# Queries and keys turned into a bank each, the experts of a token chosen by counting rivals, and four steps moved in a fused attention and expert kernel

## The chip, the cores and the metric

One Trainium2 chip, all 8 cores, one program. Each core takes 4 of the 32 sequences and no data passes between cores. The metric is the device time of the slowest core in microseconds (us). An execution's time is somewhat longer than the span from a core's first to its last instruction; both are given below.

## The reference, cut to what matters

```python
# 1 token selection: the better half (187 of 375) by score, sorted, times sigmoid(score)
scores = einsum('bnf,fo->bn', x, score_proj); top_k(scores, 187)
h = x[top] * sigmoid(scores[top])
# 2 attention over the 187 kept tokens, 8 heads of 8 channels, on layernorm(h)
q, k, v = heads(xn @ qkv_w.T + qkv_b)
attn = (q / |q|) @ (k / |k|).T * scale[head] + bias[head, l - m]
h = h + (softmax(attn) @ v) @ proj_w.T + proj_b
# 3 eight experts, two per token, on layernorm(h)
logits = xn @ Wr + br                       # [token, 8]
top_vals, top_idx = top_k(logits, 2)        # ties: the lower index first
w_full = sum(softmax(top_vals) * one_hot(top_idx))
for e in range(8):
    y += (gelu(xn @ W1[e] + b1[e]) @ W2[e] + b2[e]) * w_full[..., e]
return h + y
```

## The kernel before

The kernel is written by hand with its order spelled out: every engine has one list of calls, runs it strictly in that order, and waits on semaphores. So a call that waits holds everything behind it in its engine's list. A core's 4 sequences are numbered b = 0 to 3. The 187 kept tokens of one are two halves of 94 and 93, each on its own partitions ("tile").

**Per sequence, attention runs so.** DVE makes the reciprocal root lengths of queries and keys (`len_step`, with a logarithm and an exponential on ACT in `len_roots`), for two sequences at a time, and scales the heads (`scale_heads`, L834). ACT writes the 16-bit high parts into `stack` (`high_parts`, L479) and repeats them (`repeated_parts`, L486); POOL writes what the high part left over (`low_parts`, L352), then copies the values into `V` (`values`, L360). PE turns queries and keys with eight small transposes (`transpose_heads`, L1246) into one PSUM bank, `MC`. ACT copies the queries out (`queries_turned`, L492) and half of the keys (`keys_turned`, L500); DVE copies the other half (`transposed_keys`, L849), and waits for the ACT copy of the queries, since both read the one bank. Then PE makes eight blocks of scores (`row_max(b, 0)` to `(b, 7)`, L1265 and L1267, two banks in turn), DVE takes the row maximum of each (`split_max(b, n)`, L856), and PE turns the queries again with their maximum (`queries_less_max(b, g)`, L1275): for g = 0 it waits for the first four maxima of b, for g = 1 for all eight. After that `logits` (L1291, L1295) on PE, `exps` (L512) on ACT, `weigh` (L1310) on PE, and the normalising and projecting steps, with `divide` (L864, L866) and `add_attention` (L873) on DVE and `normed_out` (L526) on ACT.

**The sequences overlap.** PE's list makes the scores of b + 1 between the logits of b. The order around the calls that the change touches is, in each engine's own list:

- PE: ... `row_max(3,2)`, `logits(2,5)`, `normed_outputs(1)`, `row_max(3,3)`, `logits(2,6)`, `project(1)`, `queries_less_max(3,0)`, `logits(2,7)`, `row_max(3,4)` ...
- DVE: `split_max(3,0)`, `divide(1)`, `split_max(3,1)`, `split_max(3,2)`, `split_max(3,3)`, `add_attention(1)`, `split_max(3,4)` ...
- ACT: `exps(2,3)`, `exps(2,4)`, `normed_out(1)`, `exps(2,5)`, `exps(2,6)`, `queries_less_max(3,0)` ...

**Expert weights.** They come by DMA in 32 bits. ACT makes 16-bit high parts (`high_weights`, L565 to L567) after `exps(1,0)`; DVE makes the rests (`low_weights`, L986 and L987) after `split_max(2,1)`, and the rows of biases (`bias_rows`, L993 and L995) after `add_attention(0)`. `low_weights` waits for `high_weights`.

**Experts.** Tokens go through in three chunks (`CHUNKS`: sequences 0 and 1, then 2, then 3). PE makes the router's logits (`route`), DVE picks two of eight (`choose(c, i)`, 16 steps i, two of which issue two instructions): maximum, comparison, a priority against ties, maximum, one-hot, all of it again on what is left, a difference; ACT a tanh of it (`gate_weight`, L553); DVE then two weights, two products and a sum into `wfull`. PE's `first` (L1359) and `second` (L1378 to L1382) are the two layers, ACT's `gelu` (L559) between them. `second(m, part)` puts half a sequence m (0 to 7) into one of three banks; DVE's `weight` (L971) multiplies it by `wfull`; POOL adds the eight experts up for m = 0 to 5 (L372, L375) and DVE (`total`, L980) for m = 6 and 7. The last steps of DVE's list are `choose(2, 13..15)`, `weight(2,0)`, `total(6)`, `weight(2,1)` for half of the experts, `total(7)`.

Of the kernel before, what the change touches and what calls it, by code (L numbers as in the profile page):

```python
# [16 lines left out]
H, D = 8, 8  # L17
# [25 lines left out]
GATES = 16  # L43
# [45 lines left out]
def audio_tower(nc, x, small, weights, row_params, experts, w1_twice, w2_rows, b2_twice, rel_log, out):  # L89
# [7 lines left out]
    with ctx:  # L97
# [6 lines left out]
        def sem(name):  # L104
# [82 lines left out]
        prio_i = sb("prio_i", [HALF, E], i32)  # L187
        prio = sb("prio", [HALF, E])
# [10 lines left out]
        lg2 = sb("lg2", [HALF, 2 * B, E])  # L199
        eq = sb("eq", [HALF, 2 * B, E])  # L200
        oh1 = sb("oh1", [HALF, 2 * B, E])
        oh2 = sb("oh2", [HALF, 2 * B, E])
        top1 = sb("top1", [HALF, 2 * B])
        top2 = sb("top2", [HALF, 2 * B])
        pick = sb("pick", [HALF, 2 * B])
        dif = sb("dif", [HALF, 2 * B])
        th = sb("th", [HALF, 2 * B])
        wa = sb("wa", [HALF, 2 * B])
        wb = sb("wb", [HALF, 2 * B])
# [19 lines left out]
        t1_view = MC.bitcast(f16)[:, 0:4 * LQ].rearrange("p (q g l) -> p q g l", q=2, g=2)  # L229
        tokens_at = (MC, MA)  # L230
# [8 lines left out]
            dist_low ls_min inv_scale prio_done ones_set ident16_done rel_ready sq_done ln_log  # L239
            ln_root len_log len_root norm_log norm_root x_rest gate_exp gate_done experts_ready  # L240
            q_stored k_stored q_loaded k_loaded product0 products score ranks_row rank_done
            onehot_done gathered sel_out qT1_out moment_steps ln_steps xn_done xnT_ready xnT_out
            qkv_ready qkv_out len_steps qn_done stack_hi stack_lo t1_ready t1_out v_done s1_ready
            neg_max t2_ready t2_out s2_ready exp_done pv_done oT_out to_ready on_done onT_ready
            onT_out pr_ready h_done norm_steps xsT_ready xsT_out lg_ready gates0 gates1 gates2
            th_done h_ready gelu_done y_ready y_read y_sum y_out h_copied y_last out_done half_ready
            half_weighed c_small c_weights c_rows m2b_scaled t1_act kT_zero spare""".split()
        S = {n: sem(n) for n in names}
        (c_rel, c_moe, c_moe2, const_pool, const_dve, ones_done, m1c_done, hid_done, dist_ready, dist_rev,
         dist_fwd, dist_low, ls_min, inv_scale, prio_done, ones_set, ident16_done, rel_ready, sq_done,  # L250
         ln_log, ln_root, len_log, len_root, norm_log, norm_root, x_rest, gate_exp, gate_done,
         experts_ready, q_stored, k_stored, q_loaded, k_loaded, product0, products, score, ranks_row,
         rank_done, onehot_done, gathered, sel_out, qT1_out, moment_steps, ln_steps, xn_done, xnT_ready,
         xnT_out, qkv_ready, qkv_out, len_steps, qn_done, stack_hi, stack_lo, t1_ready, t1_out, v_done,
         s1_ready, neg_max, t2_ready, t2_out, s2_ready, exp_done, pv_done, oT_out, to_ready, on_done,
         onT_ready, onT_out, pr_ready, h_done, norm_steps, xsT_ready, xsT_out, lg_ready, gates0, gates1,
         gates2, th_done, h_ready, gelu_done, y_ready, y_read, y_sum, y_out, h_copied, y_last, out_done,
         half_ready, half_weighed, c_small, c_weights, c_rows, m2b_scaled, t1_act, kT_zero, spare) = [S[n] for n in names]
# [57 lines left out]
        def _(pool):  # L316
# [3 lines left out]
            nc.gpsimd.iota(prio_i[:, :], pattern=[[-1, E]], base=E, channel_multiplier=0).then_inc(const_pool, 1)  # L320
# [22 lines left out]

            pool.wait_ge(dist_fwd, 2)
# [19 lines left out]
            for b in range(B):  # L364
                low_parts(b)
                values(b)
# [13 lines left out]
        def _(act):  # L380
# [109 lines left out]
            def queries_turned(b):  # L490
                act.wait_ge(t1_ready, b + 1)
                nc.scalar.activation(qT1[:, b, :, :], t1_view[:, 0, :, :], ACT.Copy).then_inc(qT1_out, 1)  # L492

            def keys_turned(b):
                act.wait_ge(t1_ready, b + 1)
                if b >= 2:
                    act.wait_ge(kT_zero, 2)
                for hh in (2, 3):
                    q = slice(QW * hh, QW * hh + QW)
                    nc.scalar.activation(kT[q, b, :, hh, :], t1_view[q, 1, :, :], ACT.Copy).then_inc(t1_act, 1)  # L500
# [48 lines left out]
            def gate_weight(c):  # L549

                act.wait_ge(gates[c], 13)
                t = chunk_tiles(c)
                nc.scalar.activation(th[:, t], dif[:, t], ACT.Tanh, scale=0.5).then_inc(th_done, 1)  # L553
# [93 lines left out]
            exps(2, 4)  # L647
            normed_out(1)
# [37 lines left out]
        def _(dve):  # L686
# [152 lines left out]

            def transposed_keys(b, hh):  # L840


                dve.wait_ge(qT1_out, b + 1)
# [5 lines left out]
                nc.vector.tensor_copy(kT[q, b, :, hh, :], t1_view[q, 1, :, :]).then_inc(t1_out, 1)  # L849
# [70 lines left out]
            def choose(c, i):  # L920
# [15 lines left out]
                src, top, oh = (lg, top1, oh1) if i < 7 else (lg2, top2, oh2)  # L936
                if i in (1, 7):
                    nc.vector.tensor_reduce(top[:, t].rearrange("p (t o) -> p t o", o=1), src[:, t, :], AX.X,
                                            ALU.max).then_inc(gates[c], 1)
                elif i in (2, 8):  # L940
                    nc.vector.tensor_tensor(eq[:, t, :], src[:, t, :], over_e(top), ALU.is_equal).then_inc(gates[c], 1)
                elif i in (3, 9):
                    nc.vector.tensor_tensor(eq[:, t, :], eq[:, t, :], over_t(prio[:, :]), ALU.mult).then_inc(gates[c], 1)
                elif i in (4, 10):
                    nc.vector.tensor_reduce(pick[:, t].rearrange("p (t o) -> p t o", o=1), eq[:, t, :], AX.X,
                                            ALU.max).then_inc(gates[c], 1)
                elif i in (5, 11):
                    nc.vector.tensor_tensor(oh[:, t, :], eq[:, t, :], over_e(pick), ALU.is_equal).then_inc(gates[c], 1)
                elif i == 6:
                    nc.vector.scalar_tensor_tensor(lg2[:, t, :], oh1[:, t, :], -1e30, lg[:, t, :], ALU.mult,  # L950
                                                   ALU.add).then_inc(gates[c], 1)
                elif i == 12:
                    nc.vector.tensor_tensor(dif[:, t], top1[:, t], top2[:, t], ALU.subtract).then_inc(gates[c], 1)
                elif i == 13:

                    dve.wait_ge(th_done, c + 1)
                    nc.vector.tensor_scalar(wa[:, t], th[:, t], 0.5, 0.5, ALU.mult, ALU.add)
                    nc.vector.tensor_scalar(wb[:, t], th[:, t], -0.5, 0.5, ALU.mult, ALU.add).then_inc(gates[c], 1)
                elif i == 14:
# [92 lines left out]
            for c in range(TC):  # L1052
                place_column(3, c)
# [28 lines left out]
            for n in range(2, 2 + NEWTON):  # L1082
                len_step(1, n)
# [559 lines left out]
```

## Time and profile before

| | us |
|---|---|
| median of 3 runs (105.5 to 105.59) | 105.53 |
| profiled execution, its own time | 105.48 |
| its span, slowest core (0) | 103.8 |
| spans of all cores | 102.4 to 103.8 |

| engine, core 0 | busy us | share of the span |
|---|---|---|
| PE (TensorE) | 91.4 | 88% |
| DVE (VectorE) | 80.0 | 77% |
| ACT (ScalarE) | 58.7 | 57% |
| POOL (GpSimd) | 21.6 | 21% |

A timeline row gives start and duration in us, engine and source line, operation, output and inputs, shapes, how many instructions were merged, and in brackets the idle time before it with what ended it. Matmul ends are modelled and successive instructions overlap a little in the records, so the spacing from start to start is used where several follow one another. The chain that ended last is cut off after 1.1 us in this trace and shows only the last reduction, so the paths below are followed through the timelines.

### The profile page before, as it was taken

What the parts mean: (1) busy time and instruction counts of PE and PEld (TensorE: products, weight loads), DVE (VectorE), ACT (ScalarE), POOL (GpSimd) and SP (SyncE); (2) the same over time, 40 slices, a digit from 0 to 9 for tenths busy, and PEclk for the clock granted to TensorE, in tenths of its full rate; (3) what the DMA queues carried; (4) which work ended last, traced back from release to release, by engine and by line L of the source; (5) the groups of instructions that cost most, each with busy time, mean ns of one, the idle gap of its engine ahead of it and who ended that gap; (6) DMA issues with size and microseconds to landing.
All of it is one profiled execution on the core that took longest, in us unless ns stands there. A gap on an engine that the chain in (4) does not pass through costs nothing. (4 is left out here: it accounts for less than half of the span.)

```text
span 103.8 us, 2563 instructions; the slowest of 8 cores (102.4 to 103.8 us)
## 1 busy us (share of the span) xinstructions
PE 91.4 (88%) x913; PEld 69.7 (67%) x913; DVE 80.0 (77%) x291; ACT 58.7 (57%) x157; POOL 21.6 (21%) x58
## 2 busy tenths in 40 slices
PE   1999998999789999964999999997988999999920
PEld 1684996898568685643776578645846988888820
DVE  5679989999799445663878437778687899999992
ACT  3993622544726855998166666446499556464120
POOL 6560300005040000040040000000000047668710
PEclk9999999999999999999589999999999999999985
DMA  1720546960000000000000000000000000000000
GB/s 48 120 44 2 106 74 173 222 230 24 0 3 0 0 6 0 0 3 0 0 0 6 0 0 0 6 0 0 0 6 0 3 0 9 12 16 9 12 11 16
DMA packets 4514, 3.02 MB, mean 29 GB/s; under 512 B 1251, under 2 KB 4243, under 8 KB 4501
## 3 DMA queue, kind: packets, MB, share of 16 engines
q1 hardware_dynamic: 4351, 2.81, 11.7%
q8 instruction: 7, 0.11, 0.5%
q10 hardware_dynamic: 150, 0.04, 0.4%
q14 instruction: 6, 0.05, 0.2%
HBM read 2.65 MB, written 0.21 MB: 28 GB/s over the span
## 5 line engine op out<-in xcount | busy, mean ns | idle before, releaser
L856 DVE TENSOR_REDUCE stack<-s 94x2 f16<-94x374 f32 x32 | 16.8, 546 | 9.0 <-PE s L1267 8.6
L512 ACT ACTIVATE P<-s 94x376 f32<-94x376 f32 (+1 forms) x32 | 15.3, 477 | 13.7 <-PE s L1295 11.9
L1291 PE MATMUL s<-bias_k,flip 96*94 96x376 f16 (+1 forms) x64 | 16.3, 336 | 0.0
L1393 PE MATMUL s<-ident 128*128 128x128 f16 (+1 forms) x178 | 14.2, 236 | 2.3 <-POOL ident L322 2.3
L372 POOL TENSOR_TENSOR yw<-yw 94x256 f32<-94x256 f32 (+2 forms) x18 | 9.1, 504 | 33.9 <-DVE yw L971 32.9
L1393 PEld LDWEIGHTS s<-ident 128*128 128x128 f16 (+1 forms) x178 | 12.5, 109 | 3.4 <-POOL ident L322 2.3
L1265 PE MATMUL s<-bias_q,flip 96*94 96x374 f16 x32 | 11.1, 346 | 2.2 <-DVE kT L849 2.1
L559 ACT ACTIVATE hT<-s,experts_p 128x188 f32<-128x188 f32 x32 | 11.1, 417 | 2.7 <-PE s L1359 2.7
L1267 PE MATMUL s<-kT,qT 128*94 128x374 f16 x32 | 10.9, 341 | 0.0
L352 POOL TENSOR_TENSOR stack<-qn,stack 94x128 f16<-94x128 f32 x8 | 3.2, 424 | 36.8 <-ACT stack L479 36.8
L1295 PE MATMUL s<-qT,kT 128*94 128x188 f16 (+1 forms) x64 | 10.6, 247 | 0.0
L1382 PE MATMUL s<-w,hT 128*94 128x64 f32 x96 | 10.0, 249 | 0.0
L1295 PEld LDWEIGHTS s<-qT,kT 128*94 128x94 f16 (+1 forms) x64 | 8.1, 126 | 2.7
L1382 PEld LDWEIGHTS s<-w,hT 128*94 128x94 f32 x96 | 8.8, 162 | 1.4 <-issue 1.1
L1291 PEld LDWEIGHTS s<-bias_k,flip 96*94 96x94 f16 (+1 forms) x64 | 7.0, 130 | 2.5 <-issue 0.6
L1359 PE MATMUL s<-xsT,w1s 128*128 128x188 f16 x64 | 7.8, 244 | 0.3 <-ACT hT L559 0.3
L1310 PE MATMUL MB<-P,V 93*32 93x188 f32 (+1 forms) x128 | 8.0, 333 | 0.0
L1265 PEld LDWEIGHTS s<-bias_q,flip 96*94 96x94 f16 x32 | 4.0, 125 | 4.6 <-DVE kT L849 1.6
L1359 PEld LDWEIGHTS s<-xsT,w1s 128*128 128x128 f16 x64 | 5.1, 101 | 1.3 <-ACT hT L559 0.7
L743 DVE SCALAR_TENSOR_TENSOR flags<-s,sc,before 125x375 f16<-125x375 f32 x9 | 5.2, 602 | 0.5 <-PE s L1189 0.5
L849 DVE COPY kT<-s 32x376 f16<-32x376 f16 x8 | 2.7, 342 | 3.6 <-ACT qT L492 3.4
L750 DVE TENSOR_SCALAR onehot<-place,rank,gate 125x188 f32<-125x188 f32 x12 | 4.8, 436 | 0.0
(188 smaller groups left out, 171.9 us busy)
## 6 DMA issues: line engine op xcount, KB each, us to landing
bias_k<-bias_scratch SPq DMA_DIRECT2D x2, 423.0 KB, 5.3
w1raw<-w_twice_dram SPq DMA_DIRECT2D x1, 512.0 KB
bias_q<-bias_scratch SPq DMA_DIRECT2D x1, 421.5 KB, 4.4
X<-in_x_dram SPq DMA_DIRECT2D x4, 90.0 KB, 3.4
w<-w_rows_dram SPq DMA_DIRECT2D x1, 256.0 KB, 6.8
out_dram<-yo SPq DMA_DIRECT2D x4, 23.5 KB
out_dram<-yo SPq DMA_DIRECT2D x4, 23.2 KB
w_all<-weights_dram SPq DMA_DIRECT2D x1, 65.0 KB
```

The lines of the kernel that those rows point to most:

```text
L372: nc.gpsimd.tensor_tensor(yw[:, m, 0:half, :], yw[:, m, 0:half, :], yw[:, m, half:2 * half, :], ALU.add).then_inc(y_sum, 1)
L512: nc.scalar.activation(P[0:rows, pair, 2 * k:2 * k + 2, :].rearrange("p j l -> p (j l)"), s2[0:rows, 512 * k:512 * k + 2 * LQ], ACT.Exp, s ...
L559: nc.scalar.activation(hT[:, e, 2 * b:2 * b + 2, :].rearrange("p t l -> p (t l)"), layer1[n % 4][:, 0:LQ], ACT.Gelu, bias=b1c[:, e:e + 1], ...
L856: nc.vector.tensor_reduce(stack[:, b, half, 0, 2 * j:2 * j + 2, 24:25], s1[0:HALF, 512 * (n % 2):512 * (n % 2) + 2 * NSEL].rearrange("p (h ...
L1265: mm(o.rearrange("p (h m) -> p h m", h=2), flip16[:, :], bias_q[:, 2 * j:2 * j + 2, shear:shear + NSEL], start=True, stop=False)
L1267: mm(o.rearrange("p (h m) -> p h m", h=2), qT1[:, b, g, half * HALF:(half + 1) * HALF], kT[:, b, g, hh:hh + 2, 0:NSEL], start=False, stop= ...
L1291: mm(s2[0:rows, at:at + 2 * LQ].rearrange("p (h l) -> p h l", h=2), flip16[:, 0:rows], bias_k[:, part, h0:h0 + 2, shear:shear + LQ], start ...
L1295: last = mm(s2[0:rows, at + j * LQ:at + (j + 1) * LQ], kT[:, b, g, 2 * k + j, tile * HALF:tile * HALF + rows], qT2[:, g, :], start=False, ...
L1310: last = mm(MB[QW * hh:QW * hh + QW, g * LQ:(g + 1) * LQ], V[0:rows, b, tile, 4 * g + hh, :], P[0:rows, u, hh, :], start=tile == 0, stop=t ...
L1359: last = mm(layer1[n % 4][:, 0:LQ], w1s[:, e, part, :], xsT[:, 2 * b:2 * b + 2, :].rearrange("p t l -> p (t l)"), start=part == 0, stop=pa ...
L1382: last = mm(o[:, (e - at) * C:(e - at + 1) * C], hT[:, e, m, :], w2[:, e, :], start=False, stop=True, skip_group_check=True)
L1393: mm(bank[:, 0:128], operand[:, :], operand[:, :], start=True, stop=True)
```

## The change

- **Banks.** Turned queries go to bank `MC`, turned keys to bank `MA`. DVE's key copies wait for the transposes alone, no longer for ACT's copy of the queries. The wait for that copy moves into PE's `row_max(b, 0)`. The normalised tokens of the second pair go to `MB` in place of `MA`, with waits to match.
- **Roots.** `len_roots(1)` goes ahead in ACT's list, DVE's three Newton steps ahead of `split_max(1,4)`. In the first pair `rank_column(3,1)` goes behind the first two length steps.
- **Low parts.** Those of b = 0 go from POOL to DVE, between the first and the second of `place_column(3, ...)`.
- **Expert weights.** `high_weights` goes from behind `exps(1,0)` to behind `exps(2,4)`; `low_weights` and `bias_rows` go from between maxima of b = 2 to between `split_max(3,1)` and `split_max(3,2)`.
- **Choice.** Nine steps of one instruction each: every expert's logit is subtracted from every other's ([tile, 8, 8]), compared with a table `sooner` that settles ties, summed into a place, and from the place a mask, the sum of the chosen two, the difference from their mean, a tanh of it for all eight, and `wfull`. DVE's list around them is set anew.

```diff
-        t1_view = MC.bitcast(f16)[:, 0:4 * LQ].rearrange("p (q g l) -> p q g l", q=2, g=2)
-        tokens_at = (MC, MA)
+        t1_view = tuple(v[:, 0:2 * LQ].rearrange("p (g l) -> p g l", g=2) for v in (MC.bitcast(f16), MA16))
+        tokens_at = (MC, MB)
@@ POOL
-            for b in range(B):
+            values(0)
+            for b in range(1, B):
                 low_parts(b)
                 values(b)
@@ ACT
             exps(0, 6)
+            len_roots(1)
             queries_less_max(1, 0)
+            queries_keys_values(3)
             exps(0, 7)
-            queries_keys_values(3)
-            len_roots(1)
             exps(1, 0)
-            high_weights()
             exps(1, 1)
...
             exps(2, 3)
             exps(2, 4)
+            high_weights()
             normed_out(1)
             exps(2, 5)
@@ DVE
-                dve.wait_ge(qT1_out, b + 1)
+                dve.wait_ge(t1_ready, b + 1)
...
+                if i == 1:
+                    nc.vector.tensor_tensor(lead[:, t, :, :], rival, own, ALU.subtract).then_inc(gates[c], 1)
+                elif i == 2:
+                    nc.vector.tensor_tensor(lead[:, t, :, :], lead[:, t, :, :], sooner..., ALU.is_gt)
+                elif i == 3:
+                    nc.vector.tensor_reduce(place_e[:, t, :]..., lead[:, t, :, :], AX.X, ALU.add)
+                elif i == 4:
+                    nc.vector.scalar_tensor_tensor(chosen, place_e, 1.5, lg, ALU.is_lt, ALU.mult)
+                elif i == 5:
+                    nc.vector.tensor_reduce(pair, chosen, AX.X, ALU.add)
+                elif i == 6:
+                    nc.vector.scalar_tensor_tensor(dif, over_e(pair), -0.5, lg, ALU.mult, ALU.add)
+                elif i == 7:
+                    nc.vector.tensor_scalar(mask, place_e, 1.5, 0.5, ALU.is_lt, ALU.mult)
+                else:
+                    dve.wait_ge(th_done, c + 1)
+                    nc.vector.scalar_tensor_tensor(wfull, th, 1.0, mask, ALU.add, ALU.mult)
...
             scale_heads(0)
-            for c in range(TC):
-                place_column(3, c)
+            place_column(3, 0)
+            low_parts(0)
+            place_column(3, 1)
+            place_column(3, 2)
             scale_heads(1)
...
             split_max(1, 3)
-            split_max(1, 4)
             for n in range(2, 2 + NEWTON):
                 len_step(1, n)
+            split_max(1, 4)
...
             split_max(2, 1)
-            low_weights()
             split_max(2, 2)
             split_max(2, 3)
             add_attention(0)
-            bias_rows()
             split_max(2, 4)
...
             divide(1)
             split_max(3, 1)
+            low_weights()
+            bias_rows()
             split_max(3, 2)
             split_max(3, 3)
             add_attention(1)
...
-            for i in range(5, 10):
+            for i in range(5, 8):
                 choose(1, i)
-            for i in range(GATES - 10):
-                if i == 3:
-                    weight(0, 3)
-                choose(1, 10 + i)
+            weight(0, 3)
+            choose(1, 8)
+            for i in range(4):
                 choose(2, i)
             weight(1, 0)
-            for i in range(GATES - 10, 13):
+            for i in range(4, 8):
                 choose(2, i)
             weight(1, 1)
-            for i in range(13, GATES):
-                choose(2, i)
+            choose(2, 8)
             weight(2, 0)
@@ PE
 def row_max(b, n):
                 if n == 0:
+                    pe.wait_ge(qT1_out, b + 1)
                     pe.wait_ge(t1_out, 2 * b + 2)
```

## Rows read from the trace of the kernel before

**Rows 1.** Cores: span and mean granted TensorE clock of three of the eight.
```profile
core 0: 103.8 us, clock 0.968
core 1: 102.4 us, clock 0.995
core 2: 103.0 us, clock 0.983
```
**Rows 2.** Timeline of core 0, PE: the turn to sequence 2, and the turn to 3.
```profile
46.29 0.51 PE L1246 MATMUL s<-ident,stack 94*128 94x94 f16 x8 [0.81 <-POOL stack L352]
...
49.12 0.42 PE L1265 MATMUL s<-bias_q,flip 96*94 96x374 f16 x1 [1.32 <-DVE kT L849]
...
54.15 0.49 PE L1246 MATMUL s<-ident,stack 94*128 94x94 f16 x8
```
**Rows 3.** The same on core 1.
```profile
49.06 0.36 PE L1265 MATMUL s<-bias_q,flip 96*94 96x374 f16 x1 [1.32 <-DVE kT L849]
...
52.48 0.51 PE L1246 MATMUL s<-ident,stack 94*128 94x94 f16 x8
```
**Rows 4.** Windows of core 0: length, busy of five engines, granted clock, DMA.
```profile
50.00:52.00 2.00, 2.00 (x10) 1.55 (x9) 1.93 (x3) 0.48 (x2) 0.00 (x0) 0.50 0.00 0
...
64.00:68.00 4.00, 4.00 (x44) 2.68 (x41) 3.02 (x14) 2.05 (x6) 0.00 (x0) 1.00 0.01 4
```
**Rows 5.** Timeline of core 0, ACT: `high_weights`, then `exps(1,1)`.
```profile
43.02 1.04 ACT L565 ACTIVATE w1s<-w1raw 128x1024 f16<-128x1024 f32 x1
...
44.59 0.46 ACT L512 ACTIVATE P<-s 94x376 f32<-94x376 f32 x1
```
**Rows 6.** Timeline of core 0, ACT: `exps(2,4)`.
```profile
62.50 0.48 ACT L512 ACTIVATE P<-s 94x376 f32<-94x376 f32 x1 [1.09 <-PE s L1295]
```
**Rows 7.** Timeline of core 0, DVE: `low_weights` and `bias_rows` in their old places.
```profile
50.98 1.21 DVE L986 SCALAR_TENSOR_TENSOR w1s<-w1raw,w1s 128x1024 f16<-128x1024 f32 x1
...
54.09 0.47 DVE L993 TENSOR_SCALAR b2raw<-b2raw,ident 2x512 f32<-2x512 f32 x1
54.59 0.74 DVE L995 SCALAR_TENSOR_TENSOR b2rows<-b2hi,part_sign,b2raw 2x512 f16<-2x512 f16 x1
```
**Rows 8.** Timeline of core 0, DVE: `split_max(3,1)` with `(3,2)`, then `(3,3)`.
```profile
62.46 0.99 DVE L856 TENSOR_REDUCE stack<-s 94x2 f16<-94x374 f32 x2
63.74 0.55 DVE L856 TENSOR_REDUCE stack<-s 94x2 f16<-94x374 f32 x1 [0.29 <-PE s L1267]
```
**Rows 9.** Timeline of core 0, PE: `queries_less_max(3,0)`.
```profile
64.35 0.26 PE L1275 MATMUL s<-ident,stack 94*128 94x94 f16 x2
```
**Rows 10.** Timeline of core 0 around the first transposes of heads: DVE.
```profile
23.48 1.14 DVE L750 TENSOR_SCALAR onehot<-place,rank,gate 125x188 f32<-125x188 f32 x3
```
**Rows 11.** The same: PE.
```profile
25.51 0.50 PE L1246 MATMUL s<-ident,stack 94*128 94x94 f16 x8
```
**Rows 12.** Timeline of core 0, DVE: first Newton step of the second pair's roots.
```profile
42.77 0.22 DVE L767 SCALAR_TENSOR_TENSOR len_t<-qk_factor 94x64 f32<-94x64 f32 x1 [0.45 <-ACT qk_factor L443]
```
**Rows 13.** Timeline of core 0, ACT: the queries and keys of sequence 2 copied out.
```profile
47.85 0.47 ACT L492 ACTIVATE qT<-s 128x376 f16<-128x376 f16 x1
48.34 0.97 ACT L500 ACTIVATE kT<-s 32x376 f16<-32x376 f16 x2
```
**Rows 14.** Timeline of core 0, DVE: `weight(2,0)`, then the last two instructions.
```profile
98.41 0.69 DVE L971 TENSOR_TENSOR yw<-s,wfull 94x512 f32<-94x512 f32 x1
...
100.16 0.41 DVE L971 TENSOR_TENSOR yw<-s,wfull 94x256 f32<-94x256 f32 x1
100.67 1.11 DVE L980 TENSOR_REDUCE yo<-yw 94x64 f32<-94x576 f32 x1
```
**Rows 15.** Timeline of core 0, PE: its last matmuls.
```profile
98.37 0.88 PE L1382 MATMUL s<-w,hT 128*94 128x64 f32 x8
```
**Rows 16.** Timeline of core 0, DVE: a small operation without and with POOL at work.
```profile
75.41 0.19 DVE L941 TENSOR_TENSOR eq<-lg,top 94x32 f32<-94x32 f32 x1
...
92.66 0.67 DVE L960 TENSOR_TENSOR oh<-oh,wa 94x16 f32<-94x16 f32 x1
```

More of the change, by code:

```diff
@@ L186, in audio_tower @@
         wrs = sb("wrs", [128, 2, E], f16)
[L187 to L188 removed]
+        sooner = sb("sooner", [HALF, E, E])
         n_stats = sb("n_stats", [HALF, MAXTILES, 6])
@@ L198, in audio_tower @@
         lg = sb("lg", [HALF, 2 * B, E])
[L199 to L209, printed above, removed]
+        lead = sb("lead", [HALF, 2 * B, E, E])
+        place_e = sb("place_e", [HALF, 2 * B, E])
+        chosen = sb("chosen", [HALF, 2 * B, E])
+        mask = sb("mask", [HALF, 2 * B, E])
+        pair = sb("pair", [HALF, 2 * B])
+        dif = sb("dif", [HALF, 2 * B, E])
+        th = sb("th", [HALF, 2 * B, E])
         wfull = sb("wfull", [HALF, 2 * B, E])
@@ L259, in audio_tower @@
+         half_ready, half_weighed, c_small, c_weights, c_rows, m2b_scaled, t1_act, kT_zero, low0_done,
+         sooner_done, spare) = [S[n] for n in names]
         gates = (gates0, gates1, gates2)
@@ L935, in choose @@
                 dve.wait_ge(gates[c], i)
[L936 to L948, printed above, removed]
+                if i == 1:
+                    rival = lg[:, t, :].rearrange("p t (o f) -> p t o f", o=1).broadcast_to([HALF, n, E, E])
+                    own = lg[:, t, :].rearrange("p t (e o) -> p t e o", o=1).broadcast_to([HALF, n, E, E])
+                    nc.vector.tensor_tensor(lead[:, t, :, :], rival, own, ALU.subtract).then_inc(gates[c], 1)
+                elif i == 2:
+                    if c == 0:
+                        dve.wait_ge(sooner_done, 1)
+                    nc.vector.tensor_tensor(lead[:, t, :, :], lead[:, t, :, :],
+                                            sooner[:, :, :].rearrange("p (o e) f -> p o e f", o=1)
+                                            .broadcast_to([HALF, n, E, E]), ALU.is_gt).then_inc(gates[c], 1)
+                elif i == 3:
+                    nc.vector.tensor_reduce(place_e[:, t, :].rearrange("p t (e o) -> p t e o", o=1), lead[:, t, :, :],
+                                            AX.X, ALU.add).then_inc(gates[c], 1)
+                elif i == 4:
+                    nc.vector.scalar_tensor_tensor(chosen[:, t, :], place_e[:, t, :], 1.5, lg[:, t, :], ALU.is_lt,
+                                                   ALU.mult).then_inc(gates[c], 1)
+                elif i == 5:
+                    nc.vector.tensor_reduce(pair[:, t].rearrange("p (t o) -> p t o", o=1), chosen[:, t, :], AX.X,
+                                            ALU.add).then_inc(gates[c], 1)
@@ L1131, in _ @@
             norm_step(1, 0)
-            for i in range(13):
-                if 5 <= i < 5 + NEWTON:
-                    norm_step(1, i - 4)
+            for i in range(8):
+                if 3 <= i < 3 + NEWTON:
+                    norm_step(1, i - 2)
                 choose(0, i)
-                if i == 9:
+                if i == 6:
                     attention_out(B - 1)
@@ L1141, in _ @@
             norm_parts(1)
-            for i in range(13, GATES):
-                choose(0, i)
+            choose(0, 8)
             add_attention(B - 1)
@@ L1451, in _ @@
             pe.wait_ge(k_loaded, 16 * 2)
-            pe.wait_ge(sel_out, 3)
-            keep_awake(6, bank=MA)
+            pe.wait_ge(sel_out, B)
+            keep_awake(6, bank=MB)
             logits(0, 0)
```

88 lines of the change are left out of this document (46 added, 42 removed).

## The prediction

> **What bounds the kernel now.** I read the cores first. The slowest, core 0, takes 103.8 us at a mean clock of 0.968, core 1 takes 102.4 at 0.995 and core 2 103.0 [rows 1]. Then PE's timeline for its idle gaps, since PE is the busiest engine (88%). From 35 us on there are three that matter. The first two stand at the turn to sequence 2: 0.81 us for POOL's low parts, then 1.32 us for DVE's copy of the keys, on core 0 and on core 1 alike [rows 2, 3]. But core 0 reaches the turn to sequence 3 at 54.15 and core 1 at 52.48, from starts 0.06 apart: the granted clock stands at 0.50, the lower level of 1.2 GHz, in core 0's window 50 to 52, and at 1.00 otherwise [rows 2 to 4]. One such spell costs 1.6 us by the time of that turn (54.15 less 52.48 less 0.06), and 1.4 in the span. The third stands ahead of `normed_outputs(2)` and is the smallest. In the last 25 us PE is nearly solid, but it isn't what ends: its last matmuls are over at about 99.25 [rows 15], while DVE starts `weight(2,0)`, which needs its last step of choosing, only at 98.41 [rows 14]. So the middle is a list on PE, broken by waits for DVE, POOL and ACT, and the tail is bounded by DVE. The time outside the span is 105.48 - 103.8 = 1.68 us; the profiled execution is 0.05 below the median.
>
> **First pair of sequences (low parts on DVE, banks): +0.2 us, -0.4 to +0.8.** PE's list has `gather(3)`, which needs all three `place_column(3)`, ahead of the transposes, which follow it at once at 25.51 with no wait for POOL [rows 11]. So the low parts were not what came last there, the places were; and the change puts two DVE instructions, and their wait for ACT's high parts, between the first place and the other two. The three take 1.14 us from 23.48 [rows 10]. The first would be over near 23.9, the high parts come at 24.05 to 24.2, two operations on 128 elements add about 0.5 (at the 0.3 us estimated below for that size), so the last place is ready some 0.8 later than 24.62, and the transposes begin near 26.3. Given back: DVE's key copies run beside ACT's copy of the queries, which is worth 0.5 us (0.47 to 0.48 for the copy) [rows 13], although `row_max(b, 1)` still has to wait for ACT's keys, 0.97 us behind the queries [rows 13]. +0.8 less 0.5 is +0.3, and less contention in place of POOL's low parts brings it to +0.2. The ends are those of the delay alone and of the bank gain alone with half of the delay gone.
>
> **Turn to sequence 2 (roots sooner, banks): -0.65 us, -1.3 to -0.3.** The Newton steps of the second pair start at 42.77, after waiting for ACT's exponential [rows 12]. With `len_roots(1)` behind `exps(0,6)` they can start at 41.2; with one maximum let in between, the heads of 2 are scaled a full us sooner, near 42.9. Without `high_weights` in between (1.57 us from start to start [rows 5]) ACT makes `exps(1,1)` as soon as its logits are there, near 44.0, the high parts near 44.4, and POOL's low parts end near 45.65: the transposes start at about 45.7 and not 46.29 [rows 2]. ACT then copies queries from 47.25 (47.85 before), the keys from 47.7 and is done at 48.7 [rows 13]. DVE's copies now run beside that, so `row_max(2,0)` starts at 47.8 and not 49.12, but `row_max(2,1)` needs ACT's keys and starts at 48.76, where it would be 49.42 on a core without a slow spell. The gain that lasts is that 0.65. The bounds: the first block's whole gain (1.3), and half.
>
> **`low_weights` and `bias_rows` gone from sequence 2: -0.2 us, -0.4 to 0.** `low_weights` takes 1.21 us and a companion of eight columns, some 1.3 together; `bias_rows` takes 1.24 (54.09 to 55.33) [rows 7]. Most lies under PE's work on core 0; on core 1 small gaps of some 0.3 us follow before the turn to 3.
>
> **The same three in their new place: +3.8 us, +3.0 to +4.2. This is the term that decides.** ACT starts `exps(2,4)` at 62.50; the next instruction starts 0.38 later, at 62.88 [rows 6]. From there `high_weights` takes 1.66 (1.57 to the next start, 0.09 more to its end) [rows 5] and is done at 64.54. DVE has been through `split_max(3,1)` since about 62.95 [rows 8] and stands before `low_weights`, which waits for it. It starts at 64.6 and takes 1.3, `bias_rows` 1.24 [rows 7], so DVE comes to `split_max(3,2)` at 67.15 where it did so at 62.95, and is through `(3,3)` at 68.1 (two at 0.5 each [rows 8]). Queued behind the waiting instruction are exactly those two maxima, and PE's `queries_less_max(3,0)` wants four of sequence 3. It started at 64.35, 0.06 after `(3,3)` ended [rows 8, 9]; it will start at 68.15, 3.8 later. `normed_out(1)` is queued behind `high_weights` on ACT, so `project(1)` slips too, by some 0.9; inside the larger delay that costs nothing. PE has nothing else that it may run: its list is in order, and it idles from about 65.35 for 2.8 us. All that follows on PE (granted 1.00 and busy 4.00 us of 4.00 from 64 to 68 [rows 4]) moves back whole; of slack behind it the timeline has only the third gap, and the norm steps on DVE that make it move back too. The upper end is contention or a later `exps(2,4)`, the lower one some 0.8 of the gap absorbed.
>
> **The clock after that gap: +1.5 us, 0 to +2.8.** Two gaps of 0.81 and 1.32 us within 3 us brought the lower level on core 0 and not on core 1 [rows 2, 3, 4]. A gap of 2.8 us behind another of 0.6 is longer than their sum. I take one spell on every core, at 1.4 to 1.6, and zero and two of them as ends. The spell near 50 should go, as its gaps become three of 0.35 to 0.65: -1.4 on core 0 and nothing on core 2.
>
> **The tail: -0.65 us, -1.0 to 0.** DVE's way from `weight(2,0)` to the end is held by `wfull`, not by PE: it starts at 98.41, when PE is already at the last eight matmuls of m = 7, and what it reads is m = 6 [rows 14, 15]. Were `wfull` early, the end would be PE's last matmul plus the half `weight` (0.5 from start to start) and `total(7)` (1.11) [rows 14, 15]: 99.25 + 0.05 + 0.5 + 1.1 = 100.9 against 101.78, so at most 0.9 to 1.0. Is it early? A chunk's 18 instructions become 9. Of the nine, three work on 64 elements a tile, 128 for chunks 1 and 2; I estimate 0.3 each, between the 0.19 of 32 elements [rows 16] and the 0.69 of 512 [rows 14]. Chunk 0's saving is covered, as DVE waits for PE there. Chunks 1 and 2 save some 1.5 us of DVE together, so `choose(2,8)` is done by about 96.5, ahead of PE. Against it, `choose(1,1..3)` sit ahead of the norm parts of chunk 2 and are about 0.4 longer; PE loses some 0.2 of that. That gives -0.65 or so.
>
> There is a rule that speaks against this step. A small DVE operation on two inputs takes 0.19 at 75.41 and 0.67 at 92.66, on half as many elements, with POOL at work [rows 16]. The Trainium skill (GPSIMD Engine Reference, Specifications) states the cause: GpSimd shares its SBUF interfaces with VectorE, with contention where a DVE instruction has two SBUF inputs. Its sum would put half a us on each of the ten or so two-input steps of chunks 1 and 2, 5 us in all, and nothing of the tail's gain would be left; but the removed ones had the same burden, and by the rows fewer such instructions are held less often, so I keep the -0.65 and let zero be its end.
>
> **The sum.** On core 2, undisturbed before: 103.0 + 0.2 - 0.65 - 0.2 + 3.8 + 1.5 - 0.65 = 107.0. Core 0: the same terms less the 1.4 of its old spell, 103.8 - 1.4 + 4.0 = 106.4. The slowest of eight is taken, and one such core may have a somewhat longer spell: 107.1. With 1.68 outside, 108.8 us, 3.1% slower.
>
> **The rivals.**
> - **The stall, but no slow spell** (12%): 108.8 - 1.5 = 107.3. For it: core 1 kept its clock through 2.1 us of gaps. Against it: this gap alone is longer. It would show as a granted clock of 1.00 from 65 to 72 on the slowest core.
> - **The stall and more** (10%): a second spell, or a tail that gains nothing and loses what contention takes: 108.8 + 1.4 = 110.2, or 109.5.
> - **The stall is absorbed, and the change is faster** (5%): the place is PE's list from 64 to 76. If the maxima of 3 could be late without PE's later work being late, because ACT and DVE and not PE set the pace of the last attention stretch, only the gains remain: 103.0 + 0.2 - 0.65 - 0.2 - 0.65 = 101.7, with 1.68 some 103.4. The gains come to 1.3, so it decides only where more than 4.0 of the 5.3 us of stall and spell are absorbed. Against it: PE is busy for all of 64 to 68 [rows 4].
> - **The two cancel** (3%): the time stays within 0.2%, with the spell absent and 2.5 of the 3.8 absorbed.
>
> **How the numbers follow.** The forecast itself has 70%; its own range is 108.0 to 109.6. To hold 8 in 10 the range reaches down to the rival without a spell and a little up: 107.2 to 109.8. A measurement of this kernel tells about 0.2% from no change. Faster by more than that 0.05, within it 0.03, slower 0.92.
>
> **What would show each step.** PE's timeline: a gap of 2 to 3 us ahead of L1275's counterpart for `queries_less_max(3,0)`, ended by DVE's `stack` maximum; DVE idle for 1.6 us ahead of the `w1s` instruction, ended by ACT. Clock 0.5 somewhere in the 4 us after. Transposes of sequence 2 near 45.7 to 46.0, those of sequence 0 near 26.3. In the tail, `weight(2,0)` starting when PE has filled its bank and the end 1.6 us after PE's last matmul. It is wrong if DVE reaches `split_max(3,2)` less than 3 us later against the turn to sequence 3, or if PE finds the gap's work elsewhere.

## The result and the profile after

The changed kernel takes **110.01 us** (median of 4, 109.89 to 112.36) where the one before takes 105.52: ratio **1.0439, 95% interval 1.0379 to 1.0498**. Forecast were 108.8, range 107.2 to 109.8. The sign and the place are as forecast; the time lies 0.2 above the range. It comes near the rival "the stall and more" (110.2), but not by that rival's way: no core had a second spell, and the tail did gain. Medians here are over all executions; the ratios leave out the long ones, in most of which one or two cores take some 2 to 4 us more than the others. The profiled execution took 109.89 us; its cores:

```profile
core 0: 106.5 us, clock 0.971
core 3: 106.2 us, clock 0.975
core 4: 107.4 us, clock 0.959
core 6: 108.2 us, clock 0.961
```

[Rows 1] had 102.4 to 103.8. Core 6 is the slowest now and took 103.1 before; where not said otherwise, the rows below are core 6's. The line numbers have shifted: L1285 is now `queries_less_max`, L864 the maxima, L996 `low_weights`, L1344 `project`, L981 `weight`.

**The stall.** DVE's timeline:

```profile
61.09 0.54 DVE L864 TENSOR_REDUCE stack<-s 94x2 f16<-94x374 f32 x1
63.20 1.23 DVE L996 SCALAR_TENSOR_TENSOR w1s<-w1raw,w1s 128x1024 f16<-128x1024 f32 x1 [1.58 <-ACT b2hi L567]
64.34 0.16 DVE L997 SCALAR_TENSOR_TENSOR wrs<-experts_p,wrs 128x8 f16<-128x8 f32 x1
64.54 0.47 DVE L1003 TENSOR_SCALAR b2raw<-b2raw,ident 2x512 f32<-2x512 f32 x1
65.05 0.74 DVE L1005 SCALAR_TENSOR_TENSOR b2rows<-b2hi,part_sign,b2raw 2x512 f16<-2x512 f16 x1
65.72 0.99 DVE L864 TENSOR_REDUCE stack<-s 94x2 f16<-94x374 f32 x2
```

These are the rows that answer to [rows 7, 8]: after `split_max(3,1)` DVE waits 1.58 us for ACT's last weight copy, works 2.5 us on weights and biases, and only then takes the two maxima. PE's timeline, from `project(1)` on:

```profile
63.43 0.55 PE L1344 MATMUL MB<-w_all,onT 65*94 65x64 f32 x4 [0.61 <-ACT onT L526]
66.76 0.34 PE L1285 MATMUL s<-ident,stack 94*128 94x94 f16 x2 [2.79 <-DVE stack L864]
66.89 0.83 PE L1301 MATMUL s<-bias_k,flip 96*93 96x376 f16 x2
...
74.97 0.26 PE L1285 MATMUL s<-ident,stack 94*128 94x94 f16 x2
```

A gap of 0.61 and one of 2.79 stand where [rows 9] had none, and behind them a pair of matmuls takes 0.83 in place of 0.49. The windows of core 6 (length, busy of five engines, granted clock, DMA):

```profile
60.00:64.00 4.00, 3.36 (x27) 2.63 (x25) 2.18 (x5) 2.91 (x8) 0.00 (x0) 1.00 0.00 0
64.00:66.00 2.00, 0.00 (x0) 0.00 (x0) 1.93 (x5) 0.10 (x1) 0.00 (x0) 0.88 0.00 0
66.00:68.00 2.00, 1.24 (x7) 1.02 (x8) 0.89 (x3) 0.33 (x1) 0.00 (x0) 0.50 0.00 0
68.00:70.00 2.00, 2.00 (x9) 1.25 (x7) 1.22 (x4) 0.48 (x1) 0.00 (x0) 0.50 0.04 8
70.00:72.00 2.00, 2.00 (x14) 0.94 (x13) 1.08 (x10) 0.48 (x1) 0.00 (x0) 0.50 0.00 0
72.00:74.00 2.00, 2.00 (x23) 0.87 (x22) 0.84 (x2) 0.78 (x3) 0.00 (x0) 0.92 0.00 0
```

and two of core 3, which lost least:

```profile
66.00:68.00 2.00, 2.00 (x13) 1.41 (x11) 1.03 (x3) 0.81 (x2) 0.00 (x0) 0.70 0.04 8
...
70.00:72.00 2.00, 2.00 (x23) 0.89 (x22) 0.97 (x2) 0.78 (x3) 0.00 (x0) 0.95 0.00 0
```

Core 6 goes to the lower level (0.50, 1.2 GHz) still inside the gap and leaves it only after 72, so all its work from 66.8 to 72 runs low; core 3 falls once its work has begun again and is back soon after 70. Followed in half microseconds, the low stretch lasts 3.4 us on core 0 (66.3 to 69.7), 6.8 on core 4 (64.4 to 71.2) and as long on core 6 (65.5 to 72.3). So the cores that lose more are those that stay low for longer.

**The turn to sequence 2**, PE's timeline, which answers to [rows 2]:

```profile
46.64 0.34 PE L1255 MATMUL s<-ident,stack 94*128 94x94 f16 x4 [0.43 <-POOL stack L351]
...
48.72 0.36 PE L1275 MATMUL s<-bias_q,flip 96*94 96x374 f16 x1 [0.56 <-ACT qT L492]
...
49.72 0.36 PE L1275 MATMUL s<-bias_q,flip 96*94 96x374 f16 x1 [0.48 <-ACT kT L500]
```

Gaps of 0.81 and 1.32 have become 0.43, 0.56 and 0.48. No core shows a slow spell here any more.

**The tail**, DVE's timeline, which answers to [rows 14]:

```profile
101.17 0.16 DVE L972 SCALAR_TENSOR_TENSOR wfull<-th,mask 94x16 f32<-94x16 f32 x1
102.53 0.69 DVE L981 TENSOR_TENSOR yw<-s,wfull 94x512 f32<-94x512 f32 x1 [1.20 <-PE s L1393]
...
104.55 0.42 DVE L981 TENSOR_TENSOR yw<-s,wfull 94x256 f32<-94x256 f32 x1 [0.16 <-PE s L1393]
105.06 1.11 DVE L990 TENSOR_REDUCE yo<-yw 94x64 f32<-94x576 f32 x1
```

and PE's last matmuls:

```profile
103.63 0.88 PE L1393 MATMUL s<-w,hT 128*94 128x64 f32 x8
```

`wfull` is ready 1.2 us ahead of its bank; DVE waits for PE, and `total(7)` starts 1.43 us after PE's last eight matmuls start, where it took 2.30 [rows 14, 15].

Taken from mark to mark on core 6 (PE starts; before, then after), the whole difference of the span, 5.1 us, is accounted for:

| stretch | before | after | difference | forecast |
|---|---|---|---|---|
| start to transposes of sequence 1 | 30.84 | 31.03 | +0.19 | +0.2 |
| to `queries_less_max(2,1)` | 28.54 | 27.69 | -0.85 | -0.65 - 0.2 |
| to `queries_less_max(3,0)` | 4.25 | 8.04 | +3.79 | +3.8 |
| to `queries_less_max(3,1)` | 5.63 | 8.21 | **+2.58** | **+1.5** |
| to PE's last eight matmuls | 28.39 | 28.66 | +0.27 | +0.2 |
| to `total(7)` | 2.29 | 1.43 | -0.86 | -0.85 |

### The profile page after: what moved, and what is told of

Its sections match the earlier page's. It is cut to its first block, busy times and chain, and to the rows that moved or that the text cites. A ratio compares the mean times of both kernels' runs of the same rounds, so it can differ in the third digit from the quotient of the medians.

```text
span 108.2 us, 2549 instructions; the slowest of 8 cores (106.2 to 108.2 us)
## 1 busy us (share of the span) xinstructions
PE 94.0 (87%) x913; PEld 70.5 (65%) x913; DVE 77.5 (72%) x265; ACT 58.9 (54%) x157; POOL 20.9 (19%) x57
## 4 chain that ended last, share of the span: by engine, by line
PE 60%; DVE 23%; ACT 7%; issue 5%; POOL 2%; ACTq 0%; POOLq 0%; DVEq 0%
PE s L1301 8%; PE s L1404 7%; PE s L1393 6%; PE s L1275 5%; PE s L1305 4%; PE s L1277 4%; DVE stack L864 4%; PE MB L1321 3%; PE s L1370 2%; PE s L1421 2%; PE s L1236 2%; PE s L1196 2%; DVE yw L981 2%; DVE n_z L911 2%; PE s L1285 1%
## 5 line engine op out<-in xcount | busy, mean ns | idle before, releaser
L864 DVE TENSOR_REDUCE stack<-s 94x2 f16<-94x374 f32 x32 | 17.0, 546 | 13.0 <-PE s L1277 12.8
L351 POOL TENSOR_TENSOR stack<-qn,stack 94x128 f16<-94x128 f32 x6 | 2.4, 424 | 27.4 <-ACT stack L479 27.4
L505 ACT ACTIVATE qT<-s 128x188 f16<-128x188 f16 x8 | 2.6, 322 | 5.1 <-PE s L1285 5.0
L1285 PE MATMUL s<-ident,stack 94*128 94x94 f16 x16 | 2.1, 222 | 3.3 <-DVE stack L864 3.2
```

The costliest lines, as they stand in the source:

```text
L864: nc.vector.tensor_reduce(stack[:, b, half, 0, 2 * j:2 * j + 2, 24:25], s1[0:HALF, 512 * (n % 2):512 * (n % 2) + 2 * NSEL].rearrange("p (h ...
```

## The experiments

Theory: the three moved calls stall PE by 3.8 us, the clock behind the gap costs 1.6 to 2.6 more, and the other parts gain. Rivals: the loss is in the first pair or in the choice; or ACT and DVE, not the clock, slow the stretch behind the gap. The medians of the kernel before, taken beside the runs, were 105.13 in the first set and 105.46 and 105.48 in the others.

### weights_back

```diff
 ACT
             exps(1, 0)
+            high_weights()
             exps(1, 1)
...
             exps(2, 4)
-            high_weights()
 DVE
             split_max(2, 1)
+            low_weights()
             split_max(2, 2)
             split_max(2, 3)
             add_attention(0)
+            bias_rows()
             split_max(2, 4)
...
             split_max(3, 1)
-            low_weights()
-            bias_rows()
             split_max(3, 2)
```

> The changed kernel with high_weights back behind exps(1,0), low_weights and bias_rows back among the maxima of sequence 2; all else as changed. Theory (the three moved calls make a stall of 3.8 us on PE, and the low clock behind it 1.6 to 2.6): both go, the gap of 2.8 us before queries_less_max(3,0) is gone, clock 1.00 there, slowest span about 101.8 to 102.3, time 103.5 to 104.0, faster than the kernel before. Rival (the loss lies in the first pair or in the choice of experts, the weights only move it): the time stays above 107.

Measured: **104.34 us**, ratio 0.9914 (0.988 to 0.9948). On core 1, PE's `queries_less_max(2,1)`, `(3,0)` and `(3,1)`:

```profile
58.28 0.26 PE L1285 MATMUL s<-ident,stack 94*128 94x94 f16 x2
62.53 0.26 PE L1285 MATMUL s<-ident,stack 94*128 94x94 f16 x2
68.16 0.26 PE L1285 MATMUL s<-ident,stack 94*128 94x94 f16 x2
```

The steps are 4.25 and 5.63, as in the kernel before, on all eight cores. So moving three calls is the whole loss, 5.7 us, and the rest of the change gains. The time is 0.3 above the expected: the gap ahead of the transposes of sequence 2 is 0.96 and not 0.43, since `high_weights` stands again ahead of the high parts. `low_weights` and `bias_rows` between the maxima of sequence 2 cost PE nothing: from `queries_less_max(1,1)` to `(2,0)` and on to `(2,1)` it takes 6.13 and 5.62, in the changed kernel, without them, 6.12 and 5.62.

### high_back

```diff
             exps(1, 0)
+            high_weights()
             exps(1, 1)
...
             exps(2, 4)
-            high_weights()
```

> The changed kernel with high_weights alone back behind exps(1,0); low_weights and bias_rows stay between split_max(3,1) and split_max(3,2). Theory: DVE no longer waits 1.6 us for ACT, but its own 2.5 us of work still stand before two maxima that PE wants: stall of 3.8 less 1.65, some 2.1, and the transposes of sequence 2 give back their 0.6, so 2.1 plus 0 to 1.6 of clock over weights_back: 106 to 108. Rival (ACT's wait is the whole of it): about as weights_back, below 104.5.

Measured: 111.08 us, above both expectations and not below the changed kernel. Five of the six executions took 111.0 to 111.2, one 109.36. PE's `queries_less_max(3,0)` and `(3,1)` on core 5, then on core 3:

```profile
65.01 0.26 PE L1285 MATMUL s<-ident,stack 94*128 94x94 f16 x2 [1.96 <-DVE stack L864]
70.64 0.26 PE L1285 MATMUL s<-ident,stack 94*128 94x94 f16 x2
```

```profile
65.30 0.34 PE L1285 MATMUL s<-ident,stack 94*128 94x94 f16 x2 [1.97 <-DVE stack L864]
75.46 0.34 PE L1285 MATMUL s<-ident,stack 94*128 94x94 f16 x2
```

The stall shrank as expected: from `(2,1)` to `(3,0)` PE takes 6.36 (58.65 to 65.01 on core 5), 2.1 above 4.25. But a gap of 1.97 cost core 5 nothing and core 3 4.5 us (10.16 against 5.63), and core 3 stays low beyond that mark. Its windows behind the gap:

```profile
66.00:78.00 12.00, 12.00 (x67) 6.53 (x66) 6.24 (x28) 3.40 (x10) 0.00 (x0) 0.50 0.00 1
78.00:80.00 2.00, 2.00 (x19) 1.61 (x18) 0.60 (x3) 1.17 (x3) 0.00 (x0) 0.87 0.00 0
```

PE is busy for all of 12 us and the granted clock stays at 0.50; to PE's last matmuls the loss grows by another 0.6, to 5.1. All eight cores stand in the table under fill20. In the execution of 109.36 the slowest core took 107.6 at a mean clock of 0.952, which is core 1 of this profile (107.7, 0.951), whose step is 8.85: 3.2 lost, still more than the changed kernel's 2.6. Core 0 came to its first transposes 4 us late in the profiled execution; the steps within a core do not depend on that.

### fill44

```diff
             project(1)
+            pe.wait_ge(t1_out, 2 * B)
+            pe.wait_ge(t1_act, 2 * B)
+            keep_awake(44, bank=MA)
             queries_less_max(3, 0)
```

> The changed kernel with 44 idle matmuls on PE (about 2.4 us, in bank MA, result unused) between project(1) and queries_less_max(3,0), inside the gap. No wait is taken away. Theory (a part of the loss is the granted clock alone): clock 1.00 behind the gap, the stall stays at 3.8, but queries_less_max(3,1) follows (3,0) by 5.6 us on all cores and not by 7.2 to 8.2; the slowest core falls from 108.2 to about 105.6, the time to 107.3. Rival (DVE or ACT hold the stretch behind the stall): queries_less_max(3,1) still follows by 7 or more, time 109 to 110.

Measured: **107.55 us**, ratio 1.0217 (1.0182 to 1.0252). PE on core 3:

```profile
66.34 0.26 PE L1285 MATMUL s<-ident,stack 94*128 94x94 f16 x2 [0.33 <-DVE stack L864]
71.97 0.26 PE L1285 MATMUL s<-ident,stack 94*128 94x94 f16 x2
```

DVE's maxima release PE as late as in the changed kernel ((2,1) to (3,0) 8.03), but the next step is 5.63 on all eight cores. The work is the same and the two added waits change nothing (8.03 against 8.04); 44 matmuls whose result nobody reads save 2.5 us. That is the clock's share, and it settles the rival that ACT or DVE slow the stretch.

### fill20

```diff
-            keep_awake(44, bank=MA)
+            keep_awake(20, bank=MA)
```

> The changed kernel with 20 idle matmuls (1.1 us) between project(1) and queries_less_max(3,0), so that 1.7 of the 2.8 us of gap are left, with the stall as it was. Theory (what the low clock costs depends on how long PE idles, and differs from core to core): the second step of queries_less_max on the cores at 5.6, 7.2 or more, some of the eight undisturbed, the slowest core about as in the changed kernel or 1 us better: 108.5 to 110. Rival (any matmuls in the gap keep the clock): all cores 5.6, 107.4 as fill44.

Measured: two executions of 108.3 us and two of 110.57, median 109.43; the ratio of the shorter two is 1.0287 (1.0223 to 1.0351). The rival falls: some matmuls in the gap don't keep the clock, since in the shorter two as well the slowest core took 106.6 at a mean clock of 0.971 or 0.972, as core 0 of the profile (106.4, 0.971), whose step is 7.22. The step from `(3,0)` to `(3,1)` in us on the eight cores of each profile, against the idle gap ahead of it, sorted (starts of L1285 subtracted):

```
kernel        gap   step, eight cores
changed      2.79   7.18 7.19 7.22 7.23 7.23 7.23 7.91 8.21
high_back    1.97   5.63 5.63 7.14 7.18 7.19 7.22 8.85 10.16
fill20       1.67   5.63 5.63 5.63 7.22 8.67 8.71 8.72 8.73
fill44       0.33   5.63 on all eight
weights_back none   5.63 on all eight
```

In these profiles, one of each kernel, a longer gap makes the loss surer, not larger: at 2.79 no core escapes, at 1.97 two do and at 1.67 three, but the worst cores lose 4.5 and 3.1 us there against 2.6. Behind the gap of 1.97 the worst core lost more than 2.6 in all six executions, by their spans and mean clocks; for that of 1.67 the profile is of the longer kind, and in the other two the worst core lost only about 1.6. Since the slowest of eight sets the time, the half filled gap gained 1.7 us over the changed kernel in two executions and lost 0.6 in the other two. Why a core stays low for 3.4 us or for 10 is not shown by any run here.

### in_gaps

```diff
             keys_turned(2)
+            high_weights()
             exps(1, 4)
...
             exps(2, 4)
-            high_weights()
 DVE
             add_attention(0)
+            low_weights()
...
             split_max(2, 7)
+            bias_rows()
...
             split_max(3, 1)
-            low_weights()
-            bias_rows()
```

> The changed kernel with high_weights behind keys_turned(2) on ACT, low_weights behind add_attention(0) and bias_rows behind split_max(2,7) on DVE, where the changed kernel's trace shows ACT and DVE idle for about 1.4 to 2 us each. Theory: no stall on PE of more than 0.4; 103.2 to 104.0, equal to weights_back or up to 0.5 below it. Rival (these gaps are not free, each call delays exps or maxima that PE waits for): 0.5 or more above weights_back.

Measured: 107.06 us, the rival. The transposes of 3 come at 53.91 on core 0, 7.83 after those of 2, where the changed kernel takes 6.12, with a PE gap of 1.31. The 1.67 us of `high_weights` are longer than ACT's idle 1.2 us, and behind them wait `normed_out(0)` and the high parts of sequence 3. But that explains the smaller half: POOL starts the low parts 0.67 later and then takes 1.96 us for them in place of 0.81. Core 0 of in_gaps, POOL and DVE, then POOL in the changed kernel:

```profile
51.90 1.96 POOL L351 TENSOR_TENSOR stack<-qn,stack 94x128 f16<-94x128 f32 x2 [5.53 <-ACT stack L479]
52.36 1.21 DVE L996 SCALAR_TENSOR_TENSOR w1s<-w1raw,w1s 128x1024 f16<-128x1024 f32 x1
```

```profile
51.23 0.81 POOL L351 TENSOR_TENSOR stack<-qn,stack 94x128 f16<-94x128 f32 x2 [4.96 <-ACT stack L479]
```

`low_weights` stands in its new place beside POOL's low parts, and POOL is held up for as long as it runs (1.15 us more beside 1.21). In weights_back, where `low_weights` is over as the low parts begin, they take 0.82. No run moves `low_weights` alone, so this share is read from the traces and not tested. The gap cost six of the eight cores a slow spell as well: their step from `queries_less_max(2,0)` to `(2,1)` was 7.0 to 7.2 and not 5.6.

### choice_only

```diff
 on the kernel before: nine-step choose(), its order in DVE's list, sooner for prio; nothing else
```

> The kernel before with the nine-step choice and its order in DVE's list alone; banks, roots, low parts and expert weights as before. Theory (the tail was held by DVE's last steps of choosing): PE's last eight matmuls end as before or 0.3 later, the end follows them by 1.4 to 1.5 us and not by 2.3 to 2.5: span 0.55 to 0.65 shorter, time 104.5 to 104.9 where the kernel before has 105.1 to 105.5. Rival (POOL's contention with two-input operations eats it): no difference within 0.2.

Measured: 105.03 us, ratio **0.9956 (0.9933 to 0.9979)**. DVE on core 0:

```profile
95.53 0.16 DVE L962 SCALAR_TENSOR_TENSOR wfull<-th,mask 94x16 f32<-94x16 f32 x1
96.88 0.69 DVE L971 TENSOR_TENSOR yw<-s,wfull 94x512 f32<-94x512 f32 x1 [1.20 <-PE s L1377]
...
99.41 1.11 DVE L980 TENSOR_REDUCE yo<-yw 94x64 f32<-94x576 f32 x1
```

```profile
97.98 0.88 PE L1377 MATMUL s<-w,hT 128*94 128x64 f32 x8
```

From PE's last eight to `total(7)` 1.43 us, as in the changed kernel; PE's own way from `queries_less_max(3,1)` is 28.64 against 28.39. So the choice gains 0.87 and gives 0.25 back, 0.6 in the span; the measured 0.43 in the time fits inside the interval.

### tail_order

```diff
             for i in range(5):
                 norm_step(2, 4 + i)
-                choose(1, i)
-                if i == 4:
-                    weight(0, 1)
+                if i == 0:
+                    choose(1, 0)
+            weight(0, 1)
             norm_tokens(2)
             norm_parts(2)
             weight(0, 2)
-            for i in range(5, 8):
+            for i in range(1, 8):
                 choose(1, i)
```

> weights_back with choose(1,1..4) behind norm_parts(2) and weight(0,2) on DVE, where they stood partly ahead. Theory: the transposes of chunk 2 no longer wait, PE's last matmul comes 0.2 to 0.3 sooner against the turn to sequence 3, and DVE's own list, which idled 0.45 and 1.2 us ahead of its last weights, absorbs the rest: 0.2 to 0.3 below weights_back. Rival (the logits of chunk 1 are then chosen too late for weight(1,0)): no gain, or a loss.

Measured: 104.05 us, 0.29 below weights_back. The way from `queries_less_max(3,1)` to PE's last eight is 28.38 on core 0, back at the kernel before's 28.39, and the last step stays 1.43. The 0.27 was indeed the norm of chunk 2 waiting behind three wider steps.

### pool_low

```diff
 POOL
-            values(0)
-            for b in range(1, B):
+            for b in range(B):
                 low_parts(b)
                 values(b)
 DVE
             place_column(3, 0)
-            low_parts(0)
             place_column(3, 1)
```

> weights_back with the low parts of sequence 0 back on POOL, all three place_column(3) in a row again; bank split and order of the first roots stay. Theory (the low parts between the places cost PE's gather 0.8 less the gain of the banks): transposes of sequence 1, counted from the start of the program's first rank, come 0.2 to 0.6 sooner, time 0.2 to 0.6 below weights_back. Rival (POOL's low parts end later than the gather and contend with DVE, so DVE is the better place): 0.1 to 0.5 above weights_back.

Measured: 103.86 us, 0.48 below weights_back. From the rank column that reads MB first to the first maximum, DVE, pool_low on core 0:

```profile
18.90 0.58 DVE L742 SCALAR_TENSOR_TENSOR flags<-MB,sc,before 125x375 f16<-125x375 f32 x1
...
27.82 1.00 DVE L863 TENSOR_REDUCE stack<-s 94x2 f16<-94x374 f32 x2
```

weights_back on core 1:

```profile
18.70 0.58 DVE L743 SCALAR_TENSOR_TENSOR flags<-MB,sc,before 125x375 f16<-125x375 f32 x1
...
28.10 1.01 DVE L864 TENSOR_REDUCE stack<-s 94x2 f16<-94x374 f32 x2
```

8.92 against 9.40. The kernel before takes 9.30 on the same way. So the rest of the change gains 0.38 there, and the low parts on DVE lose 0.48: the loss of +0.1 that is left was a gain and a larger cost.

### small_gaps

```diff
 ACT
             exps(2, 1)
+            high_weights()      (the two weight copies)
             exps(2, 2)
...
             exps(2, 3)
+            high_biases()       (the copy of the biases)
             exps(2, 4)
-            high_weights()
 DVE
             split_max(2, 7)
+            low_weights()
...
             split_max(3, 1)
-            low_weights()
-            bias_rows()
...
             add_attention(1)
+            bias_scaled()       (first instruction of bias_rows)
...
             split_max(3, 6)
+            bias_rows()         (the second)
```

> The changed kernel with its expert weight steps split and put into idle stretches of its own trace: the two ACT copies of weights behind exps(2,1) (0.9 us idle), the copy of biases behind exps(2,3) (1.1 idle), low_weights behind split_max(2,7) (2.0 idle), the first of bias_rows behind add_attention(1) (0.7 idle), the second behind split_max(3,6) (0.5 idle). Theory: no gap on PE above 0.3 comes of them, the transposes of sequence 2 keep the 0.5 us that weights_back gives away: 0.3 to 0.6 below weights_back, 103.7 to 104.1. Rival (each is a little too long for its place): equal or slower than weights_back, as a gap near queries_less_max(2,1) or (3,0) would show.

Measured: **103.72 us**, ratio 0.9843 (0.9812 to 0.9873). The same work as in the changed kernel, but cut to the size of what is idle: `(2,1)` to `(3,0)` is 4.25 and `(3,0)` to `(3,1)` 5.63 on every core, and the gap ahead of `normed_outputs(2)` 0.81 in place of 0.76.

### combined

```diff
 small_gaps with the edits of tail_order and pool_low
```

> small_gaps, tail_order and pool_low together. Theory (the three gains lie in three separate stretches and add): small_gaps' 103.7 less 0.27 (PE's last matmul against the third turn) less 0.47 (first pair), 103.0. Rival (they meet: POOL's low parts or the later choice take up what small_gaps uses): 103.4 or more.

Measured: **102.92 us** (102.74 to 103.11, 6 runs), ratio **0.9779 (0.9742 to 0.9816)**, 2.2% faster than the kernel before and 6.4% than the changed one (102.92 / 110.01). The gains add.

## Why the prediction missed its range

- **First pair, +0.2.** Measured +0.1 on the way to the first maximum (9.40 against 9.30); the table's +0.19 holds another 0.10 by which core 6 began later. On core 0 the transposes of sequence 0 come 7.20 us after the rank column that reads MB first (19.01 to 26.21), where they came 6.57 after it (18.94 to 25.51): +0.63 where 0.8 stood. In pool_low it is 6.71, so 0.49 of the delay is the low parts', and 0.14 comes from the rest of the change. From the transposes to the first maximum it is 2.21 against 2.73: the banks gained 0.52 where 0.5 stood. That the places came last ahead of the transposes was right: PE's gather waits 0.53 us for them in the changed kernel.
- **Turn to sequence 2, -0.65, and the calls taken out there, -0.2.** Together -0.85, measured -0.85, but the agreement of the sum is luck. Taking `low_weights` and `bias_rows` out gave nothing (6.13 and 5.62 with them in weights_back, 6.12 and 5.62 without), where -0.2 stood. Taking `high_weights` out gave 0.53 (5.43 from `queries_less_max(1,0)` to `(1,1)`, 5.96 with it in weights_back, where the roots are early as well), and the banks, with what else changed there, gave the rest, 0.34 (6.13 from `(1,1)` to `(2,0)` in weights_back against the 6.47 of the kernel before on its cores without a slow spell). The row of the kernel before, core 0, and that of the changed one, core 6, for DVE's copy of the keys:

```profile
48.35 0.72 DVE L849 COPY kT<-s 32x376 f16<-32x376 f16 x2 [2.68 <-ACT qT L492]
```

```profile
47.19 0.72 DVE L857 COPY kT<-MA 32x376 f16<-32x376 f16 x2 [0.88 <-PE MA L1255]
```

The Trainium skill (PSUM — Partial Sum Buffer, PSUM bank collisions raise a hardware error) says why this takes a bank of its own: two engines may not be at the same bank and partitions at once, reads against reads included, while different banks are free of that. No run here has two engines at one bank and the same partitions at once, so the traces show only what keeping to that rule had cost: 3.4 us of DVE's idle time ended by ACT's copy of queries in the kernel before, and none of it after. PE itself now waits 0.56 us for that copy.
- **The stall, +3.8.** Measured +3.79, with the waits that were named: 1.58 us for ACT, 2.5 of work, PE idle 0.61 and 2.79.
- **The clock, +1.5: this is the step that failed.** The sum had the price of the low clock wrong on the core that sets the time: +1.5 stood, and +2.58 was measured. The forecast took "one spell on every core, at 1.4 to 1.6", and 0.1 for "one such core may have a somewhat longer spell". Six of eight cores did pay 1.6 (7.2 less 5.63), but core 4 paid 2.3 and core 6 2.6, and the time is the slowest core's. The 1.1 us that are missing (2.58 less 1.5) are the whole miss: 107.0 + 1.1 = 108.1, measured 108.2. The price had been read from core 0 of the kernel before, where the clock was low for 3.4 us behind a gap of 1.32. That is what six cores of the changed kernel paid; cores 4 and 6 fell while PE still idled and stayed low for 6.8 us. The length of a spell differs from core to core, and the forecast ought to have carried the larger of its bounds through the maximum over eight cores. Its rival "the stall and more" had the number but named a second spell or a losing tail, and neither came. That a spell would come on every core was right, and fill44 shows that the clock alone makes this term.
- **The tail, -0.65.** Measured -0.59: -0.86 at the end and +0.27 for the norm of chunk 2. The contention that was weighed against it is there: on the changed kernel's core 6 the two-input steps L952 and L965 take 0.70 and 0.66 at 97.31 and 99.25 where the same forms take 0.28 (at 90.51) and, in tail_order, 0.17. Not every such step is held: POOL is at work at 90.51 as well (89.32 to 90.97). Behind the slow ones DVE still waits 0.45 and 1.20 us for PE ahead of its last weights, so they cost nothing. The rule that the prediction took from the Trainium skill (GPSIMD Engine Reference, Specifications), on interfaces that GpSimd shares with VectorE, agrees with the two slow instructions; it decided nothing in the tail. It bears on in_gaps, where a DVE instruction with two SBUF inputs ran beside POOL's low parts.
- **The gains without the stall, 1.3 in all.** The forecast gave 103.4 for a kernel that has them and no stall; small_gaps, which is that kernel, takes 103.72.

## What to carry to other kernels

Before moving a call into a list that runs in order, ask what stands behind it on its engine and which other engine wants that, and add up the call's own wait and its length. Hide work for later in pieces no longer than the idle stretch they are put in: with the same weight steps the kernel took 110.01 us in one lump and 103.72 cut up. Look as well at which other engine works beside the new place, as POOL's slowed low parts in in_gaps show. Where a stall on PE lets its clock fall, take the price from the worst core, since the slowest one is the time.

## What the hardware did that was not expected

In the profiles a PE gap of 1.67 or 1.97 us cost some cores nothing and others 3.1 and 4.5 us, more than the 2.6 us at most that a gap of 2.79 us cost in the changed kernel's; the length of the gap alone does not set the loss. The lower level lasted 3.4 us on some cores and more than 12 on another whose PE was busy throughout. And 44 useless matmuls in that gap made the changed kernel 2.5 us faster (107.55 against 110.01), without anything else moving, while with 20 of them it took 108.3 us in two executions and 110.57 in the other two. POOL's low parts took 1.96 us beside a DVE instruction of 1.21 us on two inputs, and 0.81 us without it.
